# A two-layer gated attention, FP4 feed-forward and mixture-of-experts kernel: 26 weight-preparation stages inside the order lists, and own lists for the first and last steps

### Which function is being tuned?

```python
x = x + tanh(g_xattn[0]) * xattn0(layernorm(x), ctx, mask, ...)   # 4 query heads, 1 KV head, rotary
x = x + tanh(g_ffn[0])   * ffn0(layernorm(x), w_gate, w_up, w_down)
x = x + tanh(g_xattn[1]) * xattn1(layernorm(x), ctx, ctx, ...)    # 16 heads
x = x + tanh(g_ffn[1])   * moe(layernorm(x), Wr, br, W1, b1, W2, b2, W3, b3)

def fp4_quant_dequant(x):                       # blocks of 16 along the last axis
    scale = maximum(max(abs(xb), -1) / 6.0, 1e-12)
    idx = searchsorted(MID, abs(xb / scale))
    return GRID[idx] * sign(xb) * scale
def ffn0(x, w_gate, w_up, w_down):              # 256 -> 704 -> 256
    h = silu(fp4_linear(x, w_gate)) * fp4_linear(x, w_up)
    return fp4_linear(h, w_down)                # fp4_linear quantises x and w
```

### What does the change do?

The two preparation blocks become 26 stages with names, run once each: P.q0a to P.q2d (the quantising of three weights in four pieces), P.n0 to P.n7 (the seven transpose rounds and one transpose of biases) and P.b0 to P.b5 (B weights). The rounds alternate between banks 6, 7 and banks 4, 5, so that a round waits for the round two before it; the first B.v waits until all rounds are done. Steps -1 to 3 are replaced by one written-out list for each engine (FIRST) that holds the P stages between those of the chains, and steps 16 to 18 by another (LAST). The lists of steps 4 to 15 stay. In LAST, VectorE's three splits of the last expert weights stand at the end. Of each list only a part is shown.

```diff
+        FIRST = {
...
+            "DVE": ("A.ln@0 P.q0a@0 A.t@0 P.q0b@0 A.rk@0 A.r0@0 A.r1@0 A.s0@0 P.q0c@0 P.q0d@0 A.s1@0 P.q1a@0 P.q1b@0 A.p0@0 "
+                "A.p1@0 P.q1c@0 P.q1d@0 A.ot@0 P.q2a@0 A.out@0 A.ln@1 F.ln@0 P.q2b@0 P.q2c@0 A.t@1 P.q2d@0 A.rk@1 P.n0@0 "
+                "P.n1@0 A.r0@1 A.r1@1 P.n2@0 P.n3@0 P.n4@0 A.s0@1 W0@0 A.s1@1 F.q@0 P.n5@0 P.n6@0 W1@0 A.p0@1 A.p1@1 A.ot@1 "
+                "F.qc@0 F.p@0 W2@0 F.t@0 A.out@1 A.ln@2 F.gu0@0 F.gu1@0 F.q0a@0 F.gu2@0 P.b0@0 F.gu3@0 F.q0b@0 F.q1a@0 A.t@2 "
...
+            "PE": ("A.t@0 A.kv@0 A.q0@0 A.q1@0 A.s0@0 A.s1@0 A.t0@0 A.t1@0 A.p0@0 A.p1@0 A.ot@0 P.n0@0 P.n1@0 A.out@0 A.t@1 "
+                "A.kv@1 A.q0@1 A.q1@1 P.n2@0 P.n3@0 P.n4@0 A.s0@1 P.n5@0 P.n6@0 A.s1@1 A.t0@1 A.t1@1 A.p0@1 P.n7@0 A.p1@1 "
+                "A.ot@1 A.out@1 F.t@0 F.gu0@0 F.gu1@0 F.gu2@0 F.gu3@0 A.t@2 A.kv@2 A.q0@2 F.ht0@0 A.q1@2 A.s0@2 F.ht1@0 "
...
+        LAST = {
...
+                "B.p7@15 B.o1@15 B.out@15 R.ln@15 R.t@15 R.logit@15 R.rank@15 W0@15 W1@15 W2@15").split(),
...
+        STEADY = range(4, 16)
-        def steps(order, stages, before=None):
-            for s in range(min(LAGS), NB + max(LAGS)):
-                if before and s in before:
-                    before[s]()
+        def steps(eng, stages):
...
+            run(FIRST[eng])
+            for s in STEADY:
+                for entry in ORDER[eng]:
...
+            run(LAST[eng])
...
-            def quantise_prep(src, w):
+            def quantise_prep(i, piece):
...
+                    if piece == "a":
+                        dve.wait_ge(wF_in, 80)
+                        link(dve.tensor_reduce(qs_w[:, 2, 0:nb], blocks(v), AX.X, ALU.max, apply_absolute_value=True))
...
+                    b0, b1 = (bank[4], bank[5]) if n_ % 2 else (bank[6], bank[7])
                     dve.wait_ge(wF_hi, n_ + 1)
                     if n_ < 4:
                         w, k = (wg, wu)[n_ // 2], n_ % 2
-                        link(dve.tensor_tensor(w[:, 1, k, 0:512], bank[6][:, :], w[:, 0, k, 0:512], ALU.subtract))
+                        link(dve.tensor_tensor(w[:, 1, k, 0:512], b0[:, :], w[:, 0, k, 0:512], ALU.subtract))
...
-            steps(ORDER["DVE"], stages, {1: prep_f, 2: prep_b})
+            steps("DVE", stages)
...
+                else:
+                    pe.wait_ge(wF_done, 7)
...
                     pe.wait_ge(wF_quant, 1 + (n >= 2) + (n >= 4))
-                    if n:
-                        pe.wait_ge(wF_done, n)
+                    if n >= 2:
+                        pe.wait_ge(wF_done, n - 1)
...
-            steps(ORDER["PE"], stages, {1: prep_f})
+            steps("PE", stages)
```

More of the change, by code:

```diff
@@ L368, in gated_stack @@
         RA, RB = NT, NT * (H1 // QUAD)
+        FIRST = {
+            "SP": ("B.load@0 W@0 A.load@2 B.load@1 A.load@3 W@1 A.load@4 W@2 B.load@2 B.out@0 W@3 R.rank@0").split(),
+            "POOL": ("A.ln@0 A.ln@1 F.ln@0 A.ln@2 F.ln@1 B.ln@0 A.ln@3 F.ln@2 B.ln@1 R.ln@0 A.ln@4 R.scatter@0").split(),
[7 rows of a table added]
+                "R.logit@0 A.t@4 B.s0@1 B.s1@1 F.a0@2 B.t0@1 B.s2@1 B.t1@1").split(),
[11 rows of a table added]
+                "R.rank@0 A.rk@4 B.s3@1 F.q1c@2 F.p1@2 F.ht0@2 B.s4@1").split(),
[8 rows of a table added]
+                "B.t0@1 B.s2@1 B.p0@1 R.rank@0 A.kv@4 B.t1@1 F.ht0@2 B.t2@1 B.s3@1 A.q0@4 A.q1@4 B.p1@1").split(),
+        }
         ORDER = {
@@ L371, in gated_stack, with run @@
             "POOL": ("F.ln/1 B.ln/2 R.ln/3 A.ln/-1 R.scatter/3").split(),
[3 rows of a table removed]
-                "R.logit/3 B.s0/2 B.s1/2 B.t0/2 B.s2/2 B.t1/2").split(),
[3 rows of a table removed]
-                "B.s0/2 B.v/2 F.q0c/1 B.s1/2 F.p0/1 B.s2/2 F.q1b/1 R.rank/3 A.rk/-1 F.q1c/1 B.s3/2 F.p1/1 F.ht0/1 B.s4/2").split(),
[3 rows of a table removed]
-                "B.s1/2 R.rank/3 B.t0/2 B.s2/2 B.p0/2 B.t1/2 F.ht0/1 B.t2/2 B.s3/2 B.p1/2 A.q0/-1 A.q1/-1").split(),
-        }
-        LAGS = [int(entry.split("/")[1]) for order in ORDER.values() for entry in order]
-        def steps(order, stages, before=None):
-            for s in range(min(LAGS), NB + max(LAGS)):
-                if before and s in before:
-                    before[s]()
-                for entry in order:
[3 rows of a table added]
+                "B.s0/2 B.s1/2 B.t0/2 B.s2/2 B.t1/2").split(),
[3 rows of a table added]
+                "F.q0c/1 B.s1/2 F.p0/1 B.s2/2 F.q1b/1 R.rank/3 A.rk/-1 F.q1c/1 B.s3/2 F.p1/1 F.ht0/1 B.s4/2").split(),
[3 rows of a table added]
+                "B.t0/2 B.s2/2 B.p0/2 B.t1/2 F.ht0/1 B.t2/2 B.s3/2 B.p1/2 A.q0/-1 A.q1/-1").split(),
+        }
+        LAST = {
+            "SP": ("B.load@15 B.out@13 R.rank@13 B.out@14 R.rank@14 B.out@15 R.rank@15").split(),
+            "POOL": ("F.ln@15 B.ln@14 R.ln@13 R.scatter@13 B.ln@15 R.ln@14 R.scatter@14 R.ln@15 R.scatter@15").split(),
[7 rows of a table added]
+                "B.o1@15 R.z@15 R.t@15 R.logit@15").split(),
[6 rows of a table added]
+                "B.p7@15 B.o1@15 B.out@15 R.ln@15 R.t@15 R.logit@15 R.rank@15 W0@15 W1@15 W2@15").split(),
[7 rows of a table added]
+                "B.p6@15 B.p7@15 B.out@15 R.t@15 R.logit@15 R.rank@15").split(),
+        }
+        STEADY = range(4, 16)
+        def steps(eng, stages):
+            def run(entries):
+                for entry in entries:
+                    name, b = entry.split("@")
+                    stages[name](int(b), int(b) % 2)
+            run(FIRST[eng])
+            for s in STEADY:
+                for entry in ORDER[eng]:
                     name, lag = entry.split("/")
@@ L497, in rows_out @@
                 sp.sem_inc(R.free, 1)
-            steps(ORDER["SP"], {"A.load": load, "B.load": load_b, "W": weights, "B.out": x_out, "R.rank": rows_out})
+            steps("SP", {"A.load": load, "B.load": load_b, "W": weights, "B.out": x_out, "R.rank": rows_out})
             def expert_in(e, p):
@@ L569, in scatter @@
                             in_=r_pair[:, p, c, t], in_offset=None).then_inc((R.sc0, R.sc1)[p], 16)
-            steps(ORDER["POOL"], {"A.ln": pow_(A, a_st, a_rv, a_rs, a_nb, 3), "B.ln": pow_(B, b_st, b_rv, b_rs, b_nb, 2), "R.ln": pow_(R, r_st, r_rv, r_rs, r_nb, 2),
+            steps("POOL", {"A.ln": pow_(A, a_st, a_rv, a_rs, a_nb, 3), "B.ln": pow_(B, b_st, b_rv, b_rs, b_nb, 2), "R.ln": pow_(R, r_st, r_rv, r_rs, r_nb, 2),
                          "F.ln": pow_(F, f_st, f_rv, f_rs, f_nb, 2), "R.scatter": scatter})
@@ L781, in r_logit, with prep_hi, stage @@
                 act.activation(r_e[:, :], r_d[:, :], ACT.Exp).then_inc(R.e, 1)
-            def prep_f():
-                for n in range(7):
+            def prep_hi(n):
+                def stage(b, p):
+                    if b:
+                        return
+                    if n == 7:
+                        act.wait_ge(b12_t, 1)
+                        act.activation(b12[:, :, :, :].rearrange("p a e c -> p (a e c)"), bank[7][:, 0:P], ACT.Copy).then_inc(b12_done, 1)
+                        return
+                    b0, b1 = (bank[4], bank[5]) if n % 2 else (bank[6], bank[7])
                     act.wait_ge(wF_t, n + 1)
@@ L788, in prep_f @@
                         w, k = (wg, wu)[n // 2], n % 2
-                        act.activation(w[:, 0, k, 0:512], bank[6][:, :], ACT.Copy)
-                        act.activation(w[:, 0, k, 512:FF0], bank[7][:, 0:FF0 - 512], ACT.Copy).then_inc(wF_hi, 1)
+                        act.activation(w[:, 0, k, 0:512], b0[:, :], ACT.Copy)
+                        act.activation(w[:, 0, k, 512:FF0], b1[:, 0:FF0 - 512], ACT.Copy).then_inc(wF_hi, 1)
                     else:
@@ L793, in prep_f @@
                         rows_ = P if n < 6 else FF0 - 5 * P
[L794 to L797, removed]
+                        act.activation(wd[:, 0, c], b0[:, 0:D], ACT.Copy)
+                        act.activation(wd[0:rows_, 0, c + 1], b0[0:rows_, D:2 * D], ACT.Copy).then_inc(wF_hi, 1)
+                return stage
             def weights(j):
@@ L806, in weights @@
                 return stage
-            stages = {"W0": weights(0), "W1": weights(1), "W2": weights(2), "A.z": normalise(A, xin, a_rs, a_nb, a_z), "F.a": f_abs(0, f_z[:, :, :].rearrange("p t d -> p (t d)"), f_m), "F.a0": f_abs(1, f_h[:, 0], f_hm[:, 0]), "F.a1": f_abs(2, f_h[:, 1], f_hm[:, 1]),
+            stages = {**{f"P.n{n}": prep_hi(n) for n in range(8)}, "W0": weights(0), "W1": weights(1), "W2": weights(2), "A.z": normalise(A, xin, a_rs, a_nb, a_z), "F.a": f_abs(0, f_z[:, :, :].rearrange("p t d -> p (t d)"), f_m), "F.a0": f_abs(1, f_h[:, 0], f_hm[:, 0]), "F.a1": f_abs(2, f_h[:, 1], f_hm[:, 1]),
                       "F.z": normalise(F, x1, f_rs, f_nb, f_z),
@@ L815, in _ @@
             stages.update({f"F.gu{n}": f_gu(n) for n in range(4)})
-            steps(ORDER["ACT"], stages, {1: prep_f})
+            steps("ACT", stages)
             act.wait_ge(M.dve_ts, 1)
@@ L894, in _ @@
             dve.sem_inc(wA_done, 1)
-            def quantise_prep(src, w):
```

(87 more changed lines are left out.)

### What does the profiler show before the change?

One profiled execution on the slowest core, in us unless ns is written; L12 is line 12 of the kernel. 1 busy time (PEld: TensorE's weight loads), 2 busy tenths in 40 slices (PEclk: granted clock), 3 DMA queues, 4 the chain that ended last, 5 costly groups with the idle time before them and its releaser, 6 DMA issues.

```text
span 1677.9 us, 35703 instructions
## 1 busy us (share of the span) xinstructions
PE 1408.7 (84%) x11645; PEld 1075.7 (64%) x11646; DVE 1118.8 (67%) x2887; ACT 992.8 (59%) x2861; POOL 410.7 (24%) x560
## 2 busy tenths in 40 slices
PE   2416789999999999999997763799999999999994
PEld 1314456666666666656664431588888888888883
DVE  5567889999999989999988632444444444445442
ACT  1114488888888888888887661344445444545441
POOL 0000102112211122121121111334434343344432
PEclk9556899999999999999999975799999999999997
DMA  6002203232022321223211003452141421322224
GB/s 185 13 0 88 88 1 102 101 101 89 29 86 101 101 92 41 71 101 101 92 46 48 14 13 126 174 194 38 31 110 32 109 38 31 99 42 31 34 31 122
DMA packets 63158, 123.58 MB, mean 74 GB/s; under 512 B 13955, under 2 KB 51967, under 8 KB 58879
## 3 DMA queue, kind: packets, MB, share of 16 engines
q1 hardware_dynamic: 45743, 102.75, 17.7%
q0 software_dynamic: 17312, 19.56, 7.2%
HBM read 78.64 MB, written 48.04 MB: 75 GB/s over the span
## 4 chain that ended last, share of the span: by engine, by line
PE 47%; DVE 36%; ACT 8%; issue 5%; DMA 1%; POOL 1%; SPq 0%; DVEq 0%; ACTq 0%; POOLq 0%
PE bank L1319 13%; PE bank L1321 13%; PE bank L1320 13%; DVE b_mn L1040 4%; ACT b_ex L681 3%; PE bank L1401 2%; DVE wm L1115 2%; DVE wm L1157 1%; DVE wm L1109 1%; DVE f_hs L1101 1%; PE bank L1413 1%; DVE x L1095 1%; PE bank L1629 1%; ACT a_ex L681 1%; DVE split_room L1184 1%
## 5 line engine op out<-in xcount | busy, mean ns | idle before, releaser
L1319 PE MATMUL bank<-split_room,wm 128*128 128x256 f16 x1152 | 315.6, 274 | 8.3 <-issue 6.8
L1320 PE MATMUL bank<-split_room,wm 128*128 128x256 f16 x1152 | 315.6, 274 | 0.0
L1296 DVE SCALAR_TENSOR_TENSOR split_room<-bank,b12e,split_room 128x256 f32<-128x256 f32 x288 | 138.1, 484 | 266.1 <-ACT split_room L830 265.9
L1321 PE MATMUL bank<-split_room,wm 128*128 128x256 f16 x1152 | 315.5, 274 | 0.0
L830 ACT ACTIVATE split_room<-bank,b12e 128x256 f32<-128x256 f32 x288 | 134.1, 470 | 196.9 <-PE bank L1321 195.1
L681 ACT ACTIVATE b_ex<-bank,b_mn 128x120 f32<-128x120 f32 x512 | 176.9, 359 | 35.9 <-DVE b_mn L1040 30.3
L1319 PE MATMUL bank<-wm,split_room 128*128 128x256 f16 x576 | 157.1, 273 | 0.0
L1321 PE MATMUL bank<-wm,split_room 128*128 128x256 f16 x576 | 157.1, 273 | 0.0
L1320 PE MATMUL bank<-wm,split_room 128*128 128x256 f16 x576 | 157.1, 273 | 0.0
L627 POOL DMA_INDIRECT acc<-split_room,m_cur x72 | 116.1, 1612 | 132.3 <-ACT split_room L844 105.4
L1401 PE MATMUL bank<-b_k,b_q 128*128 128x480 f32 x256 | 134.1, 607 | 16.6 <-ACT b_q L769 16.6
(11 more groups left out here) (356 smaller groups left out, 3622.5 us busy)
## 6 DMA issues: line engine op xcount, KB each, us to landing
split_room<-in_L_ffn_W SPq DMA_DIRECT2D x48, 512.0 KB, 8.0
wsplit<-split_room SPq DMA_DIRECT2D x16, 1536.0 KB, 6.6
wm<-wsplit SPq DMA_DIRECT2D x16, 1536.0 KB, 8.6
acc<-x SPq DMA_DIRECT2D x17, 256.0 KB, 2.2
xin<-in_x SPq DMA_DIRECT2D x16, 256.0 KB
rows<-r_row SPq DMA_DIRECT2D x16, 256.0 KB, 3.5
ct<-in_ctx SPq DMA_DIRECT2D x16, 120.0 KB
cb<-in_ctx SPq DMA_DIRECT2D x16, 120.0 KB, 2.6
```

The costliest lines, as they stand in the source:

```text
L1296: dve.scalar_tensor_tensor(m_h[:, c % 3], bank[c % 4][:, TILE:2 * TILE], b12e[:, p, 1, c:c + 1], m_s[:, c % 2], ALU.add, ALU.mult).then_in ...
L1319: pe.matmul(o, lh, rh, start=start, stop=False)
L1320: pe.matmul(o, ll, rh, start=False, stop=False)
L1321: return pe.matmul(o, lh, rl, start=False, stop=stop)
```

### How fast was the old version?

| | |
|---|---|
| time, median of 3 | 1680.73 us (1680.66 to 1682.58) |
| profiled execution | 1679.51 us, span 1677.9 us |
| TensorE busy | 1408.7 us (84% of the span) |
| VectorE busy | 1118.8 us (67%) |
| ScalarE busy | 992.8 us (59%) |
| mean granted TensorE clock | 0.931 of full speed |

### Faster or slower?

The edit saved 2.2% of the run time.

| | before | after |
|---|---|---|
| time, median | 1680.7 us (1678.58 to 1682.58) | 1643.42 us (1642.42 to 1644.72) |
| profiled span | 1677.9 us | 1640.8 us |
| mean granted TensorE clock | 0.931 | 0.949 |

The ratio is 0.9775 (95% interval 0.9762 to 0.9789): about 37 us less. The time lies inside the forecast range; the forecast was 48 us less.

The account below looks back on a forecast made before the run. Latency, not throughput, was taken to bind the kernel where the change acts. The terms -43 (F preparation), -4 (B preparation), -2 (last list) and +1 (late write) gave -48 us, hence 1633 us, range 1615 to 1653 us.

Parts of the forecast that it names:

- The F preparation beside chain A: Start, sequences 0 and 1: quantising fills VectorE's idle time, rounds run beside sequence 1; about 43 of 60.5 us back.
- chain A late by 15 us over the two sequences: Sequences 0 and 1: preparation pieces run in order and don't fit every gap, delaying chain A by some 15 us.
- 24 us of rounds: F preparation block, after quantising: rounds handing one bank pair from TensorE to ScalarE to VectorE and back, about 24 us.
- Steps 2 and 3: Priced only through B preparation pieces, some 4 us gained where VectorE idles; the steady lists were said to stay.
- the B preparation: Becomes pieces in a stretch where VectorE idles 11.6 of 64 us; some 4 us more gained.
- the steady lists stay: Steady steps: the prediction said their lists stay and gave no separate term for them.
- The last lists: Last steps: the new list is given a gain of 2 us.
- hand-offs that no order removes: Last steps: claimed to bind the chain of the last sequence; the new list still got 2 us.
- The late weight splits: After the last routing: write issued some 4 to 6 us later, most of it hidden; charged 1 us.

### Why was the prediction right in direction and 11 us too hopeful?

The prediction was a sum of four terms, -43 - 4 - 2 + 1 = -48 us; the measured change is -37.3 us (1680.7 to 1643.42 us).

1. **The F preparation beside chain A: -43 us forecast, -45.5 us measured.** This is the main cause of the gain. Before, quantising (36 us) and then seven rounds through one pair of banks held VectorE, TensorE and ScalarE, a block of 60.5 us in which hardly any work of a sequence ran; VectorE had idled about 32 of 46 us just ahead of that, beside sequence 0. In the new order the quantising fills those gaps, and chain A of sequence 1 ends at 105.6 instead of 151.1 us. With the preparation put back as blocks, but two bank pairs kept, it ended at 139.0 us: 10 to 12 us are the bank pairs (the rounds took 10.8 instead of 21.2 us), 33 to 35 us the interleaving. Some of the latter may be the clock, which no run separates: in the last 22 us before the end of chain A for sequence 1 one product of keys and queries took 648 ns on average before and 392 ns after. Quantising left out of the kernel before gives 33.7 us; left out of the kernel after, only 7 to 10 us. The prediction had chain A late by 15 us over the two sequences. Of the block's 60.5 us 45.5 us came back, so 15.0 us are left; with the quantising left out of the changed kernel chain A ends 9.6 us earlier still, and the other 5.4 us were not taken apart. The forecast itself took off 2.5 us more than that lateness, 43 instead of 45.5 us, without a reason. It also counted 24 us of rounds, which included some 2.7 us of chain A behind them; the rounds themselves took 21.2 us.

2. **Steps 2 and 3: -4 us forecast, +13.1 us measured. This is the step that failed.** The prediction gave 4 us for the B preparation going into idle time of VectorE, and said that the steady lists stay. The 4 us don't show: the B block was 7.8 us of VectorE's work (169.3 to 177.1 us), and the stretch around it, from the end of chain A for sequence 1 to the end of chain F for sequence 0, took 43.2 us before and 42.8 us after. And the first list replaces steps 2 and 3 as well, and orders them otherwise than the steady lists, which the sum priced at nothing. The ends of chain F for sequences 0, 1 and 2 stand 56.7 and 58.0 us apart, where they had been 49.8 and 51.8 us. With only steps 2 and 3 back on the steady lists the intervals are 50.0 and 51.8 us and the kernel takes 1633.55 us, 9.9 us less than the changed kernel. VectorE's work in the second interval is the same within half a microsecond (47.7 and 47.3 us); the rest is more waiting, 10.3 us instead of 4.5 us, spread over several hand-offs of up to 2 us. Which swap of the list causes which stays open.

3. **The last lists: -2 us forecast, -4.3 us measured.** The prediction called the emptying bound by hand-offs that no order removes. With the steady lists back in the last three steps the kernel takes 1647.69 us, and the stretch from the last end of chain F to the last routing operation 64.7 us instead of 60.3 us. So the order did shorten it; the size was missed. Of the 6.1 us between the two profiles (66.4 and 60.3 us) the other 1.7 us lie within what kernels with the old order differ by (64.2 to 66.4 us).

4. **The late weight splits: +1 us forecast, no cost measured.** The write of the split weights is issued at 1000.9 us, 3.5 us after the end of the last routing operation, where it had been issued 2.3 us ahead of it; that part was right. But it had shared its time with the 3 MB load of the first expert (two of 1536 KB): SyncE waited 18.2 us for it then, 11.7 us now. From the last routing operation to the first matrix operation of the expert phase it is 25.6 us, against 26.6 us before; over all kernels this time is 24.3 to 26.6 us with either place of the write, so neither a cost nor a gain is shown.

5. **What the sum left out.** The steady step takes 52.3 us against about 52.0 us in the profile of before, 3.5 us in all, with the same lists. It takes about 52.3 us in every other kernel that was run as well, among them the kernel before with only the quantising left out, whose order is the old one. So the new lists alone are not its cause; what is stays open. It may be no effect of any change: executions of the kernel before took from 1678.6 to 1686.5 us, and the one profiled was among the shorter ones (1679.5 us).

At the end of chain A of sequence 1 the forecast was good to 3 us; it then fell 17 us behind in steps 2 and 3, because a list was taken for unchanged that the diff replaced. With steps 2 and 3 on the steady lists the kernel is 47 us faster than before, next to the 48 us forecast; that closeness is partly luck, as the 4 us for the B preparation and the 3.5 us of the steady stretch are made up by the start and the end of the kernel.

### What carries over to other kernels?

One-time preparation that stands as a block in front of a pipeline costs nearly its whole length: here the quantising, 36 us long, cost 33.7 us. Cut into pieces and put where the engine waits for the first items' chain, it cost about a quarter of that. A hand-written order for the first steps should end where the steady order can take over: each step more that it covers has to be compared with the steady list, and here two of them cost 10 us. When a diff replaces a list, every step in it has to be priced, not only the ones that it was written for.

### What did the runs show of the hardware?

- The write of 1.5 MB was waited for 18.2 us when issued right behind the 3 MB expert load, and for 11.7 us when issued some 6 us later, and both ended at about the same distance from the last routing operation (16.7 and 15.6 us). In the page of either profile the median of all 16 such writes, from issue to landing, is 6.6 us. The Trainium skill, "Trainium Kernel Development and Optimization", Key Constraints, says that DMAs of all issuing queues run on the same 16 DMA engines and interleave; these waits, of two transfers that SyncE issued, agree with it.
- TensorE's granted clock was 0.53 of full speed in the old preparation block, where TensorE worked 13.73 of 60.5 us, so mostly the lower of its two levels (1.2 of 2.4 GHz), and 0.75 and 0.72 from 22 to 63.4 and from 63.4 to 105.6 us of the kernel after, where it worked about 55% of the time. In the 22.6 us behind the old block it was 0.55. In both kernels it was 1.00 in the steady stretch.
- The steady step's extra time shows in one of VectorE's waits: over eleven steps it adds up to 9.9 us after and 5.5 us before, and each of the other waits agrees within 0.5 us. In the same step, after and then before, VectorE's reduction waits for the same matrix product:
```profile
507.19 0.66 DVE L1121 TENSOR_REDUCE b_mn<-bank 128x4 f32<-128x480 f32 x1 [0.94 <-PE bank L1483]
```
```profile
538.66 0.66 DVE L1040 TENSOR_REDUCE b_mn<-bank 128x4 f32<-128x480 f32 x1 [0.50 <-PE bank L1401]
```
  The wait is 0.94 us instead of 0.50 us, with the same instructions ahead of it on both engines. No run tells why.
